# Another order of the dense matmul pieces between the steps of a gated linear-attention kernel

## The chip, the cores and the metric

The kernel runs on one Trainium2 chip, on all eight cores. Each core takes one batch element of eight, [4096, 1024] in float32, with all weights; the cores exchange nothing. The time of a run is that of its slowest core, in microseconds (us). A profile is one profiled execution, and its trace has every instruction of every core; where no core is named, rows are of core 6, the slowest one of the profiled execution.

## The reference

```python
xn = _layernorm(x)                                     # x: [8, 4096, 1024]
q, k, v = xn @ W_q, xn @ W_k, xn @ W_v                 # 16 heads of 64
aK = sigmoid(xn @ Wg_K + bg_K); aC = sigmoid(xn @ Wg_C + bg_C)
# over t, for each head
C_prev = aC[..., None] * C_QV
G   = aK[..., None] * G + k[..., :, None] * (k @ C_prev)[..., None, :]
S_K = aK[..., :, None] * aK[..., None, :] * S_K + k[..., :, None] * k[..., None, :]
C_QV = C_prev + q[..., :, None] * v[..., None, :]
o_t = q @ (S_K @ C_QV - G)
attn = concat(o) @ W_o
h   = gelu(xn @ ternary(W1).T + b1)                    # 4096 wide
y   = x + attn + h @ ternary(W2).T + b2
```

The decays are products over time, so within a chunk they come as exponentials of cumulative sums of log gates.

## The kernel before

The program has two blocks, one behind the other. The first one, A, is the normalization, the attention and the conversion of W1 and W2 to ternary values; the second one, B, is the feed-forward layer. The change is in A alone. B begins when every engine is through with A.

A goes through 32 chunks of 128 rows (`c`). A chunk has eight steps (`s`): steps a, b, c, d of the recurrence for the first half of the heads (s = 0 to 3) and again for the second half (s = 4 to 7). They are short groups of small matmuls with short work on VectorE between them. Between the steps TensorE does *dense pieces*, which prepare the next chunk `n = c + 1` and finish the last one `c - 1`. `gap_units(c, CH)` gives, for each step, the list of the pieces that follow it. The kinds of piece are:

- `g`: one half (512 columns) of a gate's projection, a bias matmul (L416) and eight matmuls of 512 columns (L420, `wgk_sb` for gate K, `wgc_sb` for gate C). ScalarE empties it with an exponential into `e_scr` (L613). When both halves of a gate are there, ScalarE makes `spK` or `spC` of `e_scr` (`softplus`, L632), 1,024 wide. The variable `late` puts that call at the next step, ahead of the evictions there. The first half of gate C writes over `e_scr` and waits for `spK`.
- `cum`: a cumulative sum over the chunk, four matmuls of 128 columns (L429) of one half of `spK` or `spC`. It is the shortest piece, and ScalarE empties it with two exponentials: `EA` and `IAKp` for gate K, `ERKn` and `IRZ` for gate C (L620, L622).
- `v` (L420 with `wv_sb`), `wo` (L443, output product of chunk `c - 1`), `q` and `k` (L401, two chunks at once, so in turn in even and odd chunks): long pieces with one eviction each on ScalarE (`V_tm` L607, `out_sb` L627, `Q_fm`/`K_fm` L604).
- `col`: one matmul of 512 columns (L435) that spreads the last column of decays, which GpSimd writes into `R_sb` when both `cum` of gate K have been emptied (L358). VectorE takes it out (`decay`, `SS`, L751).

All pieces, in one running order, write two PSUM banks in turn (`pD[i % 2]`). Piece i waits until piece i - 2 has been emptied, and nothing else holds a bank. So the order of the pieces also says which eviction a piece waits for. The order is written out by hand in `gap_units`; ScalarE walks through the same lists and does its own part of steps c (`Wn_sb`, L657) and d (`attn`, L664) ahead of the evictions of the step.

`tern_slots` puts one 512 KB slice of W1 or W2 behind steps 1, 2, 6, 7 of an even chunk and 1, 2, 3, 5, 7 of an odd one. On ScalarE that is a pass of absolute values in the first half (L645) and a subtraction in the second (L652), each behind the evictions of its step. The slices come by the queue of SyncE, in turn with transposes of the normalized rows, which wait for `norm` on VectorE (L722).

On VectorE `vector_a` goes through the same steps. `of_k` (L729 to L733) multiplies the decays of gate K into k and q, `of_c` (L738 to L744) those of gate C, `decay` takes out the `col` piece, and step d writes the three parts of the state (`SCG`, L788 to L792).

An *odd chunk* below is a `c` that is odd; its lists prepare an even chunk. The halves of a gate are called K0, K1, C0, C1, for pieces `g` and `cum` alike.

Of the kernel before, what the change touches and what calls it, by code (L numbers as in the profile page):

```python
# [22 lines left out]
def gap_units(c, CH):  # L23

    n = c + 1
    i = c // 2 + 1
    gk = [("g", n, 0, 0), ("g", n, 0, 1)]
    gc = [("g", n, 1, 0), ("g", n, 1, 1)]
    one = [("cum", n, 0, 0), ("v", n, 0), ("cum", n, 0, 1)]
    two = [("cum", n, 1, 0), ("v", n, 1), ("cum", n, 1, 1)]  # L30
    col = [("col", n)]
    wo = [("wo", c - 1, 0), ("wo", c - 1, 1)]
    q = [("q", i, u) for u in range(4)]
    k = [("k", i, u) for u in range(4)]
    if c % 2 == 0:
        gaps = [gk, gc, one, two, wo + col, q[0:2], q[2:3], q[3:4]]
    else:
        gaps = [k[0:2], k[2:4], gk, gc, one, two + col, wo[0:1], wo[1:2]]

    def there(u):  # L40
        if u[0] in ("q", "k"):
            return u[1] < CH // 2
        return 0 <= u[1] < CH

    return [[u for u in g if there(u)] for g in gaps]
# [11 lines left out]
class Dense:  # L57
# [3 lines left out]
    def __init__(self, CH):  # L61
        self.order = first_units()
        for c in range(CH):
            for g in gap_units(c, CH):
                self.order += g
        self.order += [("wo", CH - 1, 0), ("wo", CH - 1, 1)]
        self.at = {u: i for i, u in enumerate(self.order)}
        self.ev = {}
        n = 0
        for u in self.order:  # L70
            n += u[0] != "col"
            self.ev[u] = n
# [8 lines left out]
def build(T=4096):  # L81
# [23 lines left out]
    with contextlib.ExitStack() as ctx:  # L105
# [71 lines left out]
        with contextlib.ExitStack() as ctxA:  # L177
# [54 lines left out]
            def four(ap, n):  # L232
                return ap.rearrange("p (a n) -> p a n", n=n)

            def last(t):
                return t[:, 127:1024:128]

            def of_chunk(t, c):

                return four(t[:, :], 256)[:, :, 128 * (c % 2):128 * (c % 2) + 128]  # L240
# [128 lines left out]
            def tensor_a(e):  # L369
# [209 lines left out]
                for c in range(CH):  # L579
                    gaps = gap_units(c, CH)  # L580
                    for s in range(8):
                        (step_a, step_b, step_c, step_d)[s % 4](c, s // 4)
                        for u in gaps[s]:
                            piece(u)
# [4 lines left out]
            def scalar_a(e):  # L589
# [91 lines left out]
                for c in range(CH):  # L681
                    gaps = gap_units(c, CH)
                    for s in range(8):
                        n = 2 * c + s // 4
                        if s % 4 == 2:
                            step_c(n)
                        elif s % 4 == 3:
                            step_d(n)
                        if late is not None:
                            softplus(late)  # L690
                            late = None
                        for u in gaps[s]:
                            evict(u)
                            if u[0] == "g" and u[3] == 1:
                                late = u
                        if tern_at.get((c, s), 64) < 64:
                            sums(tern_at[(c, s)])
                        elif tern_at.get((c, s), 64) > 64:
                            from_int(tern_at[(c, s)] - 65)
                        if c % 2 == 1 and s in (0, 2) and c + 3 + s // 2 < CH:  # L700
                            rstd(c + 3 + s // 2)
# [4 lines left out]
            def vector_a(e):  # L706
                def stats(cc):
                    xc = x_sb[:, (cc % 2) * D:(cc % 2 + 1) * D]
                    e.wait_ge(q_x[cc % 2], 16 * (cc // 2 + 1))
                    e.bn_stats(lnst[:, 0:6], xc[:, 0:512])  # L710
                    e.bn_stats(lnst[:, 6:12], xc[:, 512:1024]).then_inc(s_bn, 1)
                    e.wait_ge(s_bn, cc + 1)
                    e.bn_aggr(lnkeep[:, 2 * cc:2 * cc + 2], lnst[:, :]).then_inc(s_var, 1)

                def norm(cc):
                    xc = x_sb[:, (cc % 2) * D:(cc % 2 + 1) * D]
                    e.wait_ge(s_rstd, cc + 1)
                    if 0 < cc <= 4:
                        e.wait_ge(s_dense, dense.at[("tp", cc - 1, 1)] + 1)
                    elif cc > 4:  # L720
                        e.wait_ge(q_xn[(cc - 1) % 2], 16 * ((cc - 1) // 2 - 1))
                    e.tensor_scalar(xn_tm[:, :], xc, lnkeep[:, 2 * cc:2 * cc + 1],  # L722
                                    lnkeep[:, 2 * cc + 1:2 * cc + 2],
                                    ALU.subtract, ALU.mult).then_inc(s_xn, 1)

                def of_k(c):
                    w = c % 2
                    e.wait_ge(s_ev, max(dense.ev[("cum", c, 0, 1)], dense.ev[("k", c // 2, 3)]))
                    e.tensor_tensor(four(IAKp[w][:, :], 128), of_chunk(K_fm, c), four(IAKp[w][:, :], 128),  # L729
                                    ALU.mult).then_inc(s_Kp, 1)  # L730
                    e.tensor_tensor(four(Xs[w][:, :], 128), of_chunk(Q_fm, c), four(EA[:, :], 128),
                                    ALU.mult).then_inc(s_X, 1)
                    e.tensor_copy(EAst[w][:, :], last(EA)).then_inc(s_eaL, 1)  # L733

                def of_c(c):
                    w = c % 2
                    e.wait_ge(s_ev, dense.ev[("cum", c, 1, 1)])
                    e.tensor_tensor(four(IRZ[w][:, :], 128), of_chunk(Q_fm, c), four(IRZ[w][:, :], 128),  # L738
                                    ALU.mult).then_inc(s_Z, 1)
                    e.tensor_copy(ERst[w][:, :], last(ERKn[w])).then_inc(s_erL, 1)  # L740
                    e.tensor_tensor(PR[w][:, :], EA[:, :], ERKn[w][:, :], ALU.mult).then_inc(s_PR, 1)
                    e.wait_ge(s_erL, c + 1)
                    e.wait_ge(s_PR, c + 1)
                    e.tensor_tensor(four(ERKn[w][:, :], 128), of_chunk(K_fm, c), four(ERKn[w][:, :], 128),  # L744
                                    ALU.mult).then_inc(s_Kn, 1)

                def decay(c):
                    at = dense.at[("col", c)]
                    e.wait_ge(s_dense, at + 1)
                    e.wait_ge(s_eaL, c + 1)  # L750
                    e.tensor_tensor(four(SS[c % 2][:, :], 64), four(pD[at % 2][:, :], 64),  # L751
                                    EAst[c % 2][:, :].unsqueeze(2).to_broadcast([128, 8, 64]),
                                    ALU.mult).then_inc(s_ss, 1)
# [80 lines left out]
                def tern(c, s):  # L834
                    j = tern_at.get((c, s), 0)
                    if j == 64:
                        thresholds()
                    elif j > 64:
                        if j > 65:
                            clip(j - 66)  # L840
                        to_int(j - 65)
                        if j == 128:
                            clip(63)
# [22 lines left out]
                for c in range(CH):  # L866
                    nxt = c + 1 < CH
                    for s in range(8):
                        (step_a, step_b, step_c, step_d)[s % 4](c, s // 4)
                        if c % 2 == 0:  # L870
                            if s == 3 and nxt:
                                of_k(c + 1)
                            elif s == 5 and nxt:
                                decay(c + 1)
                                of_c(c + 1)
                        else:
                            if s in (0, 2) and c + 3 + s // 2 < CH:
                                stats(c + 3 + s // 2)
                            elif s in (1, 3) and c + 3 + s // 2 < CH:
                                norm(c + 3 + s // 2)  # L880
                            elif s == 5 and nxt:
                                of_k(c + 1)
                            elif s == 6 and nxt:
                                decay(c + 1)
                                of_c(c + 1)
                        tern(c, s)

            with nc.Block() as block:
# [197 lines left out]
```

## Time and profile before

| | us |
|---|---|
| median of 3 runs | 2140.71 (2139.72 to 2145.66) |
| the profiled execution | 2139.94 |
| its span on the slowest core (6) | 2138.4 |
| spans of the eight cores | 2129.2 to 2138.4 |
| A, about | 0 to 1165 |
| B with its weights' way in, about | 1165 to 2138 |

Rows of the timeline give the start in us, the duration in us (of a merged row, the whole), the engine, the line of the kernel, the operation, output and input, and in brackets the idle time of the engine just before and what ended it. Matmuls overlap with one another, so that their cost is the distance between starts. Some matmul records are missing: a piece with x7 had eight.

### The profile page before, as it was taken

To read this page: it belongs to the slowest core of one execution; us is meant where nothing else is said; L and a number is where in the kernel's file an instruction comes from. 1 tells how busy PE (TensorE), PEld (TensorE's weight loads), DVE (VectorE), ACT (ScalarE), POOL (GpSimd) and SP (SyncE) were. 2 spreads that over 40 slices of the span, in tenths; PEclk is the share of its full clock that TensorE was granted. 3 is DMA by queue.
4 is the path that set the end of the run, shared out by engine and by line. 5 is a ranking of instruction groups with operands and counts; after the bars stand their busy time and mean duration, and the time that the engine had idled before them with its cause. 6 is when DMAs were issued, how large, how long until landed. Compare 5 with 4: busy or idle time off the path is not lost.

```text
span 2138.4 us, 46034 instructions; the slowest of 8 cores (2129.2 to 2138.4 us)
## 1 busy us (share of the span) xinstructions
PE 1915.2 (90%) x18208; PEld 1245.0 (58%) x18368; DVE 753.7 (35%) x1307; ACT 892.8 (42%) x1676; POOL 40.0 (2%) x43
## 2 busy tenths in 40 slices
PE   3699989999999989898997169999999999999999
PEld 1466546665556546565564146666666666666665
DVE  2154545555566656666654012111111111111010
ACT  3255665656655665656643022222222222222222
POOL 1000000000000000000000000000000000000000
PEclk9899999999999999999998589999999999999999
DMA  9954445444454556455511991111111111111100
GB/s 177 177 124 109 121 129 144 113 120 128 126 141 142 154 163 183 136 158 157 154 36 41 199 202 62 60 60 51 59 60 60 60 60 60 60 60 60 60 21 21
DMA packets 226056, 225.02 MB, mean 105 GB/s; under 512 B 170260, under 2 KB 170420, under 8 KB 225848
## 3 DMA queue, kind: packets, MB, share of 16 engines
q1 hardware_dynamic: 219464, 208.95, 35.9%
q0 software_dynamic: 6384, 13.11, 3.9%
q8 instruction: 153, 2.51, 0.5%
q14 instruction: 55, 0.45, 0.1%
HBM read 143.38 MB, written 50.33 MB: 91 GB/s over the span
## 4 chain that ended last, share of the span: by engine, by line
PE 77%; ACT 6%; SPq 5%; issue 4%; DMA 4%; DVE 3%; another core or an unknown queue 0%; ACTq 0%; DVEq 0%; POOL 0%; POOLq 0%
PE pD L420 11%; PE pD L991 10%; PE pD L401 10%; PE pU L977 10%; PE pB L977 10%; PE pT L991 5%; PE pS L991 5%; PE pD L443 4%; SPq L944 2%; SPq L941 2%; DMA wgc_sb<-wgc 2%; PE pD L429 2%; ACT spC L632 1%; ACT IAKp L622 1%; DMA wstage<-w 1%
## 5 line engine op out<-in xcount | busy, mean ns | idle before, releaser
L1003 ACT ACTIVATE h_fm<-pU,b_sb 128x256 bf16<-128x256 f32 x256 | 121.3, 474 | 538.8 <-PE pU L977 538.7
L977 PE MATMUL pU<-xnB_fm,W1T 128*128 128x256 bf16 x2048 | 246.2, 274 | 49.8 <-DMA W1T<-w1scr 49.8
L977 PEld LDWEIGHTS pU<-xnB_fm,W1T 128*128 128x128 bf16 x2048 | 201.0, 98 | 77.4 <-issue 50.2
L977 PE MATMUL pB<-xnB_fm,W1T 128*128 128x256 bf16 x2048 | 244.7, 273 | 0.0
L991 PE MATMUL pD<-W2T,h_fm 128*128 128x512 bf16 x1008 | 222.8, 379 | 0.8
L977 PEld LDWEIGHTS pB<-xnB_fm,W1T 128*128 128x128 bf16 x2048 | 200.6, 98 | 23.3
L991 PEld LDWEIGHTS pD<-W2T,h_fm 128*128 128x128 bf16 x1024 | 100.4, 98 | 120.7
L1003 ACT ACTIVATE h_fm<-pB,b_sb 128x256 bf16<-128x256 f32 x256 | 121.3, 474 | 102.4 <-PE pB L977 102.4
L1031 DVE TENSOR_TENSOR outB_sb<-pT,xB_sb 128x512 f32<-128x512 f32 x16 | 11.1, 691 | 356.8 <-PE pT L991 356.8
L613 ACT ACTIVATE e_scr<-pD 128x512 f32<-128x512 f32 x128 | 75.5, 596 | 136.1 <-PE pD L420 133.6
L991 PE MATMUL pT<-W2T,h_fm 128*128 128x512 bf16 x496 | 111.7, 384 | 21.7 <-DMA W2T<-w2scr 20.9
L420 PE MATMUL pD<-wv_sb,xn_fm 128*128 128x512 bf16 x464 | 118.7, 394 | 13.8 <-ACT IAKp L622 8.4
L420 PE MATMUL pD<-wgc_sb,xn_fm 128*128 128x512 bf16 x511 | 124.8, 388 | 5.0 <-issue 2.6
L401 PE MATMUL pD<-xn_fm,wq_sb 128*128 128x256 bf16 x1024 | 121.5, 275 | 3.6 <-ACT out_sb L627 0.9
L756 DVE TENSOR_TENSOR M_sb<-pU,consts_s 128x512 bf16<-128x512 f32 x128 | 82.5, 686 | 117.7 <-PE pU L501 117.7
L401 PE MATMUL pD<-xn_fm,wk_sb 128*128 128x256 bf16 x1024 | 118.8, 275 | 4.9 <-DMA wk_sb<-wk 4.9
L420 PE MATMUL pD<-wgk_sb,xn_fm 128*128 128x512 bf16 x511 | 122.2, 382 | 0.8
L443 PE MATMUL pD<-wo_sb,attn 128*128 128x512 bf16 x495 | 115.3, 381 | 3.2 <-DVE ERKn L744 2.2
L991 PE MATMUL pS<-W2T,h_fm 128*128 128x512 bf16 x496 | 112.3, 379 | 0.8
L401 PEld LDWEIGHTS pD<-xn_fm,wk_sb 128*128 128x128 bf16 x1024 | 98.5, 99 | 19.8 <-issue 5.2
L401 PEld LDWEIGHTS pD<-xn_fm,wq_sb 128*128 128x128 bf16 x1024 | 97.6, 99 | 18.3 <-issue 6.0
L1012 DVE TENSOR_TENSOR xB_sb<-xB_sb,yp_sb 128x1024 f32<-128x1024 f32 x32 | 39.1, 1222 | 195.5 <-DMA yp_sb<-ypart 195.5
(124 smaller groups left out, 2543.3 us busy)
## 6 DMA issues: line engine op xcount, KB each, us to landing
wstage<-w SPq DMA_DIRECT2D x128, 512.0 KB, 4.9
x_sb<-x SPq DMA_DIRECT2D x32, 512.0 KB, 4.7
xB_sb<-x SPq DMA_DIRECT2D x32, 512.0 KB, 4.5
y<-outB_sb SPq DMA_DIRECT2D x32, 512.0 KB, 3.0
xnpart<-xn_fm SPq DMA_DIRECT2D x16, 512.0 KB, 3.5
ypart<-out_sb SPq DMA_DIRECT2D x32, 256.0 KB, 3.0
w1scr<-wout SPq DMA_DIRECT2D x32, 256.0 KB, 4.9
w2scr<-wout SPq DMA_DIRECT2D x32, 256.0 KB, 4.6
```

Source lines behind the costliest of these rows:

```text
L401: mm = e.matmul(out[:, 256 * b:256 * (b + 1)], w[:, D * k + 128 * j:D * k + 128 * (j + 1)], xn_fm[cc % 2][:, 256 * k:256 * (k + 1)], start ...
L420: mm = e.matmul(out[:, :], xn_fm[(cc // 2) % 2][:, at:at + 128], W[n][:, D * k + 512 * h:D * k + 512 * (h + 1)], start=(kind == "v" and k ...
L429: mm = e.matmul(out[:, 128 * j:128 * (j + 1)], sp[g][:, 512 * h + 128 * j:512 * h + 128 * (j + 1)], maski, start=(j == 0), stop=(j == 3), ...
L443: mm = e.matmul(out[:, :], attn[cc % 2][:, 128 * k:128 * (k + 1)], W["wo"][:, D * k + 512 * h:D * k + 512 * (h + 1)], start=(k == 0), stop ...
L613: e.activation(e_scr[:, 512 * h:512 * (h + 1)], src[:, :], AF.Exp, scale=-1.0).then_inc(s_ev, 1)
L756: return e.tensor_tensor(four(dst, 128), four(src[:, :], 128), mask[:, None, :].to_broadcast([128, 4, 128]), ALU.mult)
L941: e.dma_start(W1T[:, FF * d_:FF * (d_ + 1)], dw1s[:, 128 * d_:128 * (d_ + 1)], transpose=True).then_inc(q_w1t, 16)
L944: e.dma_start(W2T[:, D * f_:D * (f_ + 1)], dw2s[:, 128 * f_:128 * (f_ + 1)], transpose=True).then_inc(q_w2t, 16)
L977: mm = e.matmul(out, W1T[:, FF * k + 128 * fc:FF * k + 128 * (fc + 1)], xnB[ti % 2][:, 256 * k:256 * (k + 1)], start=(k == 0), stop=(k == ...
L991: mm = e.matmul(f2_banks[r][:, :], h_fm[:, at:at + 128], W2T[:, D * fc + 512 * (r % 2):D * fc + 512 * (r % 2) + 512], start=(fc == 0), sto ...
L1003: e.activation(h_fm[:, 256 * fc:256 * (fc + 1)], f1_banks[fc % 4][:, 0:256], AF.Gelu, bias=b1_sb[:, fc:fc + 1]).then_inc(s_h, 1)
L1012: e.tensor_tensor(xc, xc, yp_sb[:, (cc % 2) * D:(cc % 2 + 1) * D], ALU.add).then_inc(s_half, 1)
```

## The change

The lists of `gap_units` are written anew, and on VectorE `decay` of an odd chunk moves from step 6 to step 7, behind the state's writes.

```diff
-    one = [("cum", n, 0, 0), ("v", n, 0), ("cum", n, 0, 1)]
-    two = [("cum", n, 1, 0), ("v", n, 1), ("cum", n, 1, 1)]
+    cum = [[("cum", n, g, h) for h in range(2)] for g in range(2)]
+    v = [("v", n, 0), ("v", n, 1)]
...
+    with_gc = [gc[0], cum[0][0], gc[1]]
     if c % 2 == 0:
-        gaps = [gk, gc, one, two, wo + col, q[0:2], q[2:3], q[3:4]]
+        gaps = [gk, with_gc, [v[0], cum[0][1]], [v[1], cum[1][0]], [wo[0], cum[1][1], wo[1]] + col,
+                q[0:2], q[2:3], q[3:4]]
     else:
-        gaps = [k[0:2], k[2:4], gk, gc, one, two + col, wo[0:1], wo[1:2]]
+        gaps = [k[0:2], k[2:4], gk, with_gc, [v[0], cum[0][1]], [cum[1][0], v[1], cum[1][1]],
+                wo[0:1] + col, wo[1:2]]
...
                             elif s == 6 and nxt:
+                                of_c(c + 1)
+                            elif s == 7 and nxt:
                                 decay(c + 1)
-                                of_c(c + 1)
```

Instructions are the same in number and size; ScalarE's evictions and the banks follow the new lists. Three places show it.

TensorE in an odd chunk, from the first half of gate C to step b of the second head group, before:

```order
L416 MATMUL pD<-bias,consts_s 128x512
L420 MATMUL pD<-wgc_sb,xn_fm 128x512 x8
L416 MATMUL pD<-bias,consts_s 128x512
L420 MATMUL pD<-wgc_sb,xn_fm 128x512 x8
L456 MATMUL pU<-Xs,IAKp 128x128 x8
L467 MATMUL pB<-ERKn,IRZ 128x128 x8
L429 MATMUL pD<-consts_s,spK 128x128 x4
L420 MATMUL pD<-wv_sb,xn_fm 128x512 x8
L429 MATMUL pD<-consts_s,spK 128x128 x4
L481 MATMUL pT<-Xs,SCG 64x128 x8
L490 MATMUL pT<-U_sb,Kt 64x128 x8
```

The same place after the change (line numbers are higher by 3):

```order
L419 MATMUL pD<-bias,consts_s 128x512
L423 MATMUL pD<-wgc_sb,xn_fm 128x512 x8
L432 MATMUL pD<-consts_s,spK 128x128 x4
L419 MATMUL pD<-bias,consts_s 128x512
L423 MATMUL pD<-wgc_sb,xn_fm 128x512 x8
L459 MATMUL pU<-Xs,IAKp 128x128 x8
L470 MATMUL pB<-ERKn,IRZ 128x128 x8
L423 MATMUL pD<-wv_sb,xn_fm 128x512 x8
L432 MATMUL pD<-consts_s,spK 128x128 x4
L484 MATMUL pT<-Xs,SCG 64x128 x8
L493 MATMUL pT<-U_sb,Kt 64x128 x8
```

The first cumulative sum has gone from behind step a to between the two halves of gate C, so the second half of gate C now takes the bank of the first half with only the sum between them.

ScalarE at the same place, from `spK` on, before:

```order
L632 ACTIVATE spK<-e_scr,cbias 128x1024
L613 ACTIVATE e_scr<-pD 128x512 x2
L645 ACTIVATE wstage,accm<-wstage 128x1024
L632 ACTIVATE spC<-e_scr,cbias 128x1024
L620 ACTIVATE EA<-pD 128x512
L622 ACTIVATE IAKp<-pD 128x512
L607 ACTIVATE V_tm<-pD 128x512
L620 ACTIVATE EA<-pD 128x512
L622 ACTIVATE IAKp<-pD 128x512
```

After:

```order
L635 ACTIVATE spK<-e_scr,cbias 128x1024
L616 ACTIVATE e_scr<-pD 128x512
L623 ACTIVATE EA<-pD 128x512
L625 ACTIVATE IAKp<-pD 128x512
L616 ACTIVATE e_scr<-pD 128x512
L648 ACTIVATE wstage,accm<-wstage 128x1024
L635 ACTIVATE spC<-e_scr,cbias 128x1024
L610 ACTIVATE V_tm<-pD 128x512
L623 ACTIVATE EA<-pD 128x512
L625 ACTIVATE IAKp<-pD 128x512
```

The two evictions of the first cumulative sum stand ahead of gate C's second eviction, the slice's pass and `spC`, where they stood behind all three.

VectorE in an odd chunk, steps c and d of the second head group, before:

```order
L756 TENSOR_TENSOR M_sb<-pU,consts_s 128x512 x2
L751 TENSOR_TENSOR SS<-pD,EAst 128x512
L738 TENSOR_TENSOR IRZ<-Q_fm,IRZ 128x1024
L740 CAST ERst<-ERKn 128x8
L741 TENSOR_TENSOR PR<-EA,ERKn 128x1024
L744 TENSOR_TENSOR ERKn<-K_fm,ERKn 128x1024
L788 TENSOR_TENSOR SCG<-pB,EAst 128x256
L790 TENSOR_TENSOR SCG<-pS,SS 128x256
L792 TENSOR_TENSOR SCG<-pS,ERst 128x256
```

After:

```order
L759 TENSOR_TENSOR M_sb<-pU,consts_s 128x512 x2
L741 TENSOR_TENSOR IRZ<-Q_fm,IRZ 128x1024
L743 CAST ERst<-ERKn 128x8
L744 TENSOR_TENSOR PR<-EA,ERKn 128x1024
L747 TENSOR_TENSOR ERKn<-K_fm,ERKn 128x1024
L791 TENSOR_TENSOR SCG<-pB,EAst 128x256
L793 TENSOR_TENSOR SCG<-pS,SS 128x256
L795 TENSOR_TENSOR SCG<-pS,ERst 128x256
L754 TENSOR_TENSOR SS<-pD,EAst 128x512
```

`SS`, which empties the bank of the `col` piece, now stands behind the three writes of the state.

## Rows read from the trace of the kernel before

**Rows 1.** The page: span, and busy time, share and instructions of TensorE.

```profile
span 2138.4 us, 46034 instructions; the slowest of 8 cores (2129.2 to 2138.4 us)
...
PE 1915.2 (90%) x18208; PEld 1245.0 (58%) x18368; DVE 753.7 (35%) x1307; ACT 892.8 (42%) x1676; POOL 40.0 (2%) x43
```

**Rows 2.** Waits of TensorE, 60 to 1200 us: total us, times, longest.

```profile
PE pD L429 <- ACT IAKp L622: 46.2, 31, 1.8
PE pD L435 <- ACT V_tm L607: 10.6, 15, 0.7
PE pD L420 <- ACT IAKp L622: 8.4, 15, 0.7
PE pD L429 <- ACT e_scr L613: 5.3, 6, 1.9
```

**Rows 3.** Timeline of TensorE in an odd chunk, gate C to step d.

```profile
413.57 1.89 PE L420 MATMUL pD<-wgc_sb,xn_fm 128*128 128x512 bf16 x8 [0.16 <-issue]
...
417.33 0.40 PE L456 MATMUL pU<-Xs,IAKp 64*128 64x128 bf16 x8
...
421.39 0.38 PE L429 MATMUL pD<-consts_s,spK 128*128 128x128 bf16 x4 [1.26 <-ACT IAKp L622]
421.70 0.41 PE L481 MATMUL pT<-Xs,SCG 64*64 64x128 bf16 x8
...
423.31 1.67 PE L420 MATMUL pD<-wv_sb,xn_fm 128*128 128x512 bf16 x7 [0.53 <-ACT IAKp L622]
...
425.93 0.38 PE L435 MATMUL pD<-R_sb,consts_s 128*128 128x512 bf16 x1 [0.72 <-ACT V_tm L607]
...
428.75 0.25 PE L527 MATMUL pT<-F_sb,SCG 64*64 64x128 bf16 x2
```

**Rows 4.** Timeline of ScalarE in the same chunk.

```profile
414.51 1.14 ACT L632 ACTIVATE spK<-e_scr,cbias 128x1024 bf16<-128x1024 f32 x1
415.74 0.60 ACT L613 ACTIVATE e_scr<-pD 128x512 f32<-128x512 f32 x1
417.50 0.60 ACT L613 ACTIVATE e_scr<-pD 128x512 f32<-128x512 f32 x1 [1.16 <-PE pD L420]
417.99 1.05 ACT L645 ACTIVATE wstage<-wstage 128x1024 f32<-128x1024 f32 x1
...
419.03 1.14 ACT L632 ACTIVATE spC<-e_scr,cbias 128x1024 bf16<-128x1024 f32 x1
420.07 0.58 ACT L620 ACTIVATE EA<-pD 128x512 bf16<-128x512 f32 x1
420.54 0.59 ACT L622 ACTIVATE IAKp<-pD 128x512 bf16<-128x512 f32 x1
```

**Rows 5.** Timeline of TensorE in the even chunk behind it.

```profile
442.55 1.89 PE L420 MATMUL pD<-wv_sb,xn_fm 128*128 128x512 bf16 x7
446.25 0.38 PE L429 MATMUL pD<-consts_s,spK 128*128 128x128 bf16 x4 [1.80 <-ACT IAKp L622]
...
455.23 0.41 PE L481 MATMUL pT<-Xs,SCG 64*64 64x128 bf16 x8
```

**Rows 6.** ScalarE in the even chunk.

```profile
437.82 1.15 ACT L632 ACTIVATE spK<-e_scr,cbias 128x1024 bf16<-128x1024 f32 x1
```

**Rows 7.** ScalarE in the odd chunk in which `spK` comes latest.

```profile
620.56 1.15 ACT L652 ACTIVATE wout<-wstage,cbias 128x1024 bf16<-128x1024 f32 x1 [3.45 <-DMA w1scr<-wout]
...
622.58 1.14 ACT L632 ACTIVATE spK<-e_scr,cbias 128x1024 bf16<-128x1024 f32 x1
```

**Rows 8.** TensorE in that chunk.

```profile
624.66 0.38 PE L429 MATMUL pD<-consts_s,spK 128*128 128x128 bf16 x4 [1.85 <-ACT e_scr L613]
```

**Rows 9.** Windows there: us, busy of engines (records), granted clock, DMA share, GB/s.

```profile
620.00:628.00 8.00, 5.07 (x39) 2.21 (x37) 4.39 (x8) 7.25 (x12) 0.00 (x0) 1.00 0.53 121
628.00:634.00 6.00, 4.94 (x35) 2.47 (x36) 3.87 (x6) 3.11 (x7) 1.06 (x1) 0.72 0.58 148
```

**Rows 10.** VectorE in the odd chunk: the `col` piece and the state.

```profile
427.95 0.68 DVE L751 TENSOR_TENSOR SS<-pD,EAst 128x512 f32<-128x512 f32 x1
...
430.79 0.43 DVE L788 TENSOR_TENSOR SCG<-pB,EAst 128x256 bf16<-128x256 f32 x1
```

**Rows 11.** Waits of TensorE on core 1, 60 to 1150 us.

```profile
PE pD L429 <- ACT e_scr L613: 7.4, 10, 1.7
```

## The prediction

> **What bounds the kernel now.** I read the page first: TensorE is busy 90% of the span [rows 1], so only what it does or waits for can move the time, and the change touches block A alone. Next the waits of TensorE in A [rows 2]: of some 100 us that it waits there, about 65 are of the kind that the change is about, a piece that waits until ScalarE has emptied the bank two pieces back: 46.2 us at cumulative sums, 10.6 us at the `col` piece, and about 8 us at `v`. Last the timelines of one odd and one even chunk, piece by piece. The waits are almost the same in each chunk: in an odd one 1.26, 0.53 and 0.72 us [rows 3], in an even one 1.80 us [rows 5]. Why the 1.26: sum K0 is done early, but ScalarE first has to empty C1, pass over a slice and make `spC`, and only at 420.07 gets to the two exponentials of K0 [rows 4], whose bank sum K1 wants. So it is ScalarE's queue that is late, not the sum's own work. What the change is worth hangs on whether that queue gets shorter, or is met at another piece.
>
> Prices between engines, from these rows: ScalarE begins 0.10 to 0.17 us behind the last matmul of a piece, one eviction takes 0.60 us, two in a row start 0.48 apart, and TensorE goes on 0.25 us behind the end (421.13 to 421.39). A long piece takes 1.73 us between starts, one with its bias 1.95 (413.57 to 417.33 is 1.73 + 0.22 + 1.73 and the switch to a step), a sum 0.22, or 0.31 with a step behind it (421.39 to 421.70).
>
> **The change in an odd chunk.** I count from the start of step a of the second head group, 417.33 [rows 3], and call e the end of `spK` on that scale. Here e is -1.68 (414.51 + 1.14) [rows 4]. C0 leaves TensorE free at -2.04.
>
> (1) Sum K0 now follows C0 and needs `spK`: it starts at e + 0.25, or -2.04 if that is later. Before it had until +0.55, a slack of 2.
>
> (2) C1 takes C0's bank. C0 is emptied behind `spK` (e + 0.10, 0.60 long [rows 4]), so C1 starts at e + 0.95. Before, C1 followed C0 at once. This is a new wait; even without a late `spK` it cannot be less than 0.17 + 0.60 + 0.25 less the sum's 0.22, some 0.8 us. Behind C1 step a comes 2.04 later, at e + 2.99.
>
> (3) From there `spC` ends 2.84 later, as now (417.33 to 420.17 [rows 4]): C1's eviction, the slice's pass and `spC` are in the way as before. What is gone is the pair of exponentials of K0, done during C1. Behind `spC` stand `v`'s eviction, then two for K1: its end is 1.46 behind the end of `spC`, and the second `v`, whose bank that is, starts 0.25 later, at e + 2.99 + 2.84 + 1.46 + 0.25 = e + 7.54. On the way K1 itself waits for nothing (the 1.26 is gone), sum C0 waits about 0.3 and this `v` about 0.7 (before 0.53).
>
> (4) Behind `v`: 1.73, sum C1 0.31, step c 0.68, about 0.1 until `v` is emptied, `wo` 1.73, `col` 0.31. The 0.72 us at `col` is gone, since `wo` stands between. Step d starts at e + 12.42.
>
> Now it starts at 428.75, that is 11.42 [rows 3], or later by what a late `spK` costs now beyond its slack. So this chunk, with e = -1.68, gains 0.7 us, and a chunk breaks even at e = -1.0. I read e in all 15 odd chunks in the same way. It varies since the pass over the slice ahead of `spK` waits for a DMA in nearly each of them; the latest is +1.54 [rows 7]. Two chunks at the end have no slice any more: gain 0.8 each. One is the chunk above. Four lie at -0.97 to -0.56: they lose 0.8 us together. Eight lie at -0.3 or later: there now, too, the lateness is paid (1.85 us in the latest [rows 8], 5.3 us in six of them [rows 2]), so the difference stays at 0.6, 4.7 us together. Sum: 4.7 + 0.8 - 0.7 - 1.6 = +3.3 us with its sign for slower.
>
> **In an even chunk**, counted from its step a at 432.42: `spK` (437.82, 1.15 long [rows 6]) is there before C0 is through, so K0 waits for nothing. C1 waits for C0's eviction as in (2): 0.95. Then `v` and K1 follow without a wait, since K0 was emptied during C1: the 1.80 us [rows 5] is gone. The first `wo` stands close behind the second `v` (0.2 us). The second `wo` takes the bank of the first with only sum C1 between: 0.9 us. Together 2.1 us against 1.8 at K1 and 0.2 at C1 with the seam between them. Step b at 22.7 against 22.81 (455.23) [rows 5]: a gain of 0.1 us, in 16 chunks 1 to 1.5; where C0's eviction begins 0.3 later, as in three of them, a loss of 0.2. I take -1 us.
>
> **VectorE.** `of_c` comes 0.6 us earlier and `SS` some 3 us later. `SS` then ends about 1.6 us behind the last product of step d (three writes 0.33 apart, then 0.60) [rows 10]; on TensorE `wo` and step a, 2.2 us, cover it before the first gate piece of the next chunk takes that bank. Cost nothing; with that cover gone it would be 1.6 us a chunk. GpSimd's `R_sb` has 3 us to spare, and the transposes of SyncE's queue some 11. Nothing there is moved past another DMA. Cost nothing too.
>
> **The clock.** On this core the granted clock falls to 1.2 GHz four times in A, each time right behind the waits of an odd chunk (one is in the second window [rows 9]: 28% of 6 us lost), and each costs 1.7 us. The change moves the idle time: by (1) and (2) e + 2.8 us of it, cut by sum K0, now stands ahead of C1 (1.8 at e = -1, 4.3 at the latest e), and what stands around K1 and C0 shrinks from 1.6 us to 1.0. A single wait of 1.85 did not lower the clock (1.00 in the first window [rows 9]). Bounds: no fall at all, -6.8 us; a fall in each of the eleven odd chunks with e of -0.9 or later, eleven instead of four, +11.9 us. I take one or two more than now, +2 us, since the new stretches are longer than the one that did nothing, but are cut by the sum and lie between dense pieces.
>
> Sum: 3.3 - 1 + 2 = +4.3 us on the profiled execution's 2139.94 (span 2138.4), whose distance from the median of the runs, 0.8 us, I leave on it: 2140.7 + 4.3 = 2145.0. So 65 us of waits go, and about as much comes back in other places.
>
> **Rivals.** (A) *Slower: the clock falls in the odd chunks.* The stretch ahead of C1 is what decides. If it brings a fall in nearly each odd chunk whose `spK` comes late, +11.9 replaces +2: 2155; with half of them 2149. Cores with later transfers have more of these chunks (core 1 waits 7.4 us for `spK` where this one waits 5.3 [rows 11]), and the slowest core counts. For it: four falls behind idle stretches shorter than the new ones. Against: the 1.85 that did nothing. The Trainium skill, in TensorE: Matmul & The Clock Gate, section on psum-queue depth-cycling, says that a kernel which cycles through PSUM banks and so idles for short times between groups of matmuls has its clock swing between the two levels. By that rule this rival would hold, since it is just such waits that the change lengthens in odd chunks; the trace agrees in kind, with 0.72 granted in the second window of [rows 9]. Chance 0.28.
>
> (B) *Slower, ScalarE later still.* If what is ahead of `spK` in an odd chunk comes another 1 us late everywhere, 15 chunks lose 0.6 us: 9 us instead of 3.3, 2151. Nothing in the change delays it. Chance 0.05.
>
> (C) *Faster: transfers in time, the clock stays.* With e near -2 in all odd chunks each gains 0.8 us: -12, even chunks -1, clock -6.8: 2121; with only the clock's part and my 3.3 - 1, 2136, and halfway 2130. Against: e is a matter of DMAs that the change leaves alone. Chance 0.08.
>
> (D) *The waits simply go.* A short piece beside a long one hides its evictions, and the new waits of (2) do not exist: 2140.7 - 65 = 2076. It would need C0 emptied within 0.22 us; one eviction takes 0.60. Chance 0.02.
>
> (E) That the change does not do what it says (waits moved, none removed) is my forecast's own mechanism. Chance of the forecast 0.57.
>
> **Numbers.** 2145.0. About 0.3%, 6.4 us, is what a measurement of this kernel can tell from no change. Within it, 2134.3 to 2147.1: the forecast, 0.57. Slower: A and B, 0.33. Faster: C and D, 0.10. The range takes in the forecast and A and B up to 2157, and stops at 2134, with some 0.15 left out.
>
> **What would show it.** The waits of TensorE: at L429 for `IAKp`, 46 us now, next to nothing; a new one of C1 for `e_scr`, about 0.9 us in each even chunk and 0.5 in each odd one, some 22 us in all; another of sum K0 for `spK` in odd chunks, e + 2.3, some 30 us in all; second `wo` for `out_sb` 0.9 us, 16 times; `v` behind K1 0.7 us, 15 times; `col` none. Odd chunks longer by 0.2 us on average, even ones shorter by 0.1. The granted clock of odd chunks tells A. I am wrong if C1 starts less than 0.5 us behind sum K0, or if falls of the clock are far from five.

## The result, and the profile after

| | before | after |
|---|---|---|
| median, us | 2141.15 (2139.72 to 2145.66, 6 runs) | 2129.93 (2125.15 to 2133.44, 6 runs) |
| profiled execution, us | 2139.94 | 2128.81 |
| spans of the eight cores, us | 2129.2 to 2138.4, mean 2134.3 | 2113.8 to 2127.3, mean 2122.3 |
| slowest core | 6 | 7 |

The ratio is 0.9945, with a 95% interval of 0.9934 to 0.9957: 11 us faster. The forecast was 2145.0 with a range of 2134 to 2157. The sign was wrong. (In some executions one half of the chip runs at a lower granted clock: ratios leave out those that this made more than about 1% longer, medians further below can contain them, and where a *mean core of all executions* is given, it is taken over the halves of the chip that this did not touch.)

The mean core of all executions went from 2135.1 us (the kernel before as it ran beside the experiments) to 2122.2, with standard errors of 0.1 and 0.8. Of these 12.8 us, 2.4 (standard error 0.5) are the clock: one minus the granted clock, times the span, is 63.1 us before and 60.6 after.

The page of the kernel after, core 7, first its span and busy times, as in [rows 1]:

```profile
span 2127.3 us, 46194 instructions; the slowest of 8 cores (2113.8 to 2127.3 us)
...
PE 1930.6 (91%) x18368; PEld 1248.2 (59%) x18368; DVE 754.6 (35%) x1307; ACT 888.8 (42%) x1676; POOL 46.2 (2%) x43
```

Then the waits of TensorE on core 7, 60 to 1200 us (total, times, longest), which answer to [rows 2]:

```profile
PE pD L432 <- ACT spK L635: 20.4, 9, 4.3
PE pD L419 <- ACT e_scr L616: 16.3, 29, 0.9
PE pD L446 <- ACT out_sb L630: 11.6, 15, 0.8
PE pD L423 <- ACT IAKp L625: 7.0, 15, 0.5
...
PE pD L432 <- ACT V_tm L610: 3.6, 15, 0.4
```

The 46.2 us at K1 and the 10.6 at `col` are gone. What stands in their place is what was forecast: C1 behind `e_scr`, the second `wo` behind the first one's eviction, `v` behind `IAKp`, sum C0 behind `V_tm`, and sum K0 behind `spK`. These five rows are 58.9 us on core 7; the four of [rows 2] were 70.5 on core 6.

The timeline of TensorE in an odd chunk of core 7, the same chunk as in [rows 3], here with `spK` in time (start, duration, then in brackets idle before and releaser):

```profile
408.89 0.38 PE L432 MATMUL pD<-consts_s,spK 128*128 128x128 bf16 x4
409.80 0.38 PE L419 MATMUL pD<-bias,consts_s 128*128 128x512 bf16 x1 [0.52 <-ACT e_scr L616]
...
411.83 0.40 PE L459 MATMUL pU<-Xs,IAKp 64*128 64x128 bf16 x8
...
414.12 0.39 PE L432 MATMUL pD<-consts_s,spK 128*128 128x128 bf16 x4
...
415.40 0.38 PE L432 MATMUL pD<-consts_s,spC 128*128 128x128 bf16 x4 [0.21 <-ACT V_tm L610]
416.27 1.89 PE L423 MATMUL pD<-wv_sb,xn_fm 128*128 128x512 bf16 x8 [0.49 <-ACT IAKp L625]
...
420.83 0.38 PE L438 MATMUL pD<-R_sb,consts_s 128*128 128x512 bf16 x1
```

ScalarE in the same stretch, which answers to [rows 4]:

```profile
407.61 1.14 ACT L635 ACTIVATE spK<-e_scr,cbias 128x1024 bf16<-128x1024 f32 x1
409.06 0.60 ACT L616 ACTIVATE e_scr<-pD 128x512 f32<-128x512 f32 x1 [0.31 <-PE pD L423]
409.55 0.59 ACT L623 ACTIVATE EA<-pD 128x512 bf16<-128x512 f32 x1
410.03 0.60 ACT L625 ACTIVATE IAKp<-pD 128x512 bf16<-128x512 f32 x1
...
414.57 0.58 ACT L610 ACTIVATE V_tm<-pD 128x512 bf16<-128x512 f32 x1
415.05 0.59 ACT L623 ACTIVATE EA<-pD 128x512 bf16<-128x512 f32 x1
415.53 0.60 ACT L625 ACTIVATE IAKp<-pD 128x512 bf16<-128x512 f32 x1
```

These rows show how the end of a wait is priced. C0 is emptied at 409.66 and C1's bias matmul starts at 409.80, 0.14 us behind it. `IAKp` ends at 416.13 and `v` starts at 416.27, again 0.14. But sum C0, at 415.40, is 0.25 behind the end of `V_tm` (415.15). The prediction had 0.25 for all of them, from one restart of sum K1 (421.13 to 421.39). From 60 to 1140 us on all eight cores it is 0.14 at C1's bias matmul in 250 of 250 cases, and 0.25 at the second `wo` in 120 of 120; at this `v` it is 0.14 in 90 of 120.

The trace of the kernel before has a restart of the shorter kind too. The `v` of [rows 3] has one record missing (x7), so that it began 0.22 us ahead of the 423.31 shown, at 423.09. ScalarE's eviction there is

```profile
422.36 0.59 ACT L622 ACTIVATE IAKp<-pD 128x512 bf16<-128x512 f32 x1
```

and ends at 422.95, 0.14 us ahead of it.

TensorE in the even chunk behind it, which answers to [rows 5]:

```profile
431.99 0.39 PE L432 MATMUL pD<-consts_s,spK 128*128 128x128 bf16 x4
433.33 0.38 PE L419 MATMUL pD<-bias,consts_s 128*128 128x512 bf16 x1 [0.95 <-ACT e_scr L616]
...
437.78 0.39 PE L432 MATMUL pD<-consts_s,spK 128*128 128x128 bf16 x4
...
445.67 1.89 PE L446 MATMUL pD<-wo_sb,attn 128*128 128x512 bf16 x8 [0.78 <-ACT out_sb L630]
447.39 0.38 PE L438 MATMUL pD<-R_sb,consts_s 128*128 128x512 bf16 x1
```

The 1.80 us at K1 (437.78 now) became 0.95 at C1 and 0.78 at the second `wo`.

**Chunk by chunk.** Every chunk on every core, from the start of one step a to the next, was read from the two traces. Where the clock does not fall, the halves of a chunk are alike on all eight cores:

| us | before | after |
|---|---|---|
| even chunk (first + second half) | 18.46 + 15.07 = 33.53 | 16.91 + 16.42 = 33.33 |
| odd chunk, `spK` in time | 18.94 + 15.09 = 34.03 | 19.99 + 12.98 = 32.97 |

So an even chunk gains 0.20 us and an odd one 1.06, if `spK` is in time. With e as in the prediction (the end of `spK`, counted from 18.94 us behind the start of the odd chunk), each us that `spK` ends later than e = -1.8 is paid in full after the change; before it had slack until about e = -0.4. Break-even is e = -0.75, and the prediction said -1.0.

**The clock.** The granted clock in chunks 1 to 29 (c counted from 0), the steady part, in which falls are counted here and below: before, 27 falls to the lower level on the eight cores, 24 of them right behind K1 and sum C0 of odd chunks and 3 in even chunks, behind the 1.80 us wait at K1. After, 15, all in the first half of odd chunks, around the wait for `spK`; none at the old places. On core 6 one of them is here (windows: us, busy of PE, PEld, DVE, ACT, POOL, granted clock, DMA share, GB/s), beside the two waits that stand there in its timeline:

```profile
600.00:606.00 6.00, 4.43 (x72) 2.45 (x70) 3.06 (x7) 3.62 (x6) 0.00 (x0) 1.00 0.48 189
606.00:612.00 6.00, 5.52 (x34) 2.50 (x35) 1.85 (x4) 3.62 (x7) 0.00 (x0) 0.72 0.86 232
```

```profile
606.18 0.38 PE L432 MATMUL pD<-consts_s,spK 128*128 128x128 bf16 x4 [1.75 <-ACT spK L635]
606.87 0.38 PE L419 MATMUL pD<-bias,consts_s 128*128 128x512 bf16 x1 [0.30 <-ACT e_scr L616]
```

It costs what one cost in [rows 9]: 28% of 6 us, 1.7 us. `spK` ended at 606.04, so that sum K0 too went on 0.14 us behind it.

### The profile page after: what moved, and what is told of

It reads as the page before. It is cut to its first block, busy times and chain, and to the rows that moved or that the text cites. A ratio compares the mean times of both kernels' runs of the same rounds, so it can differ in the third digit from the quotient of the medians.

```text
span 2127.3 us, 46194 instructions; the slowest of 8 cores (2113.8 to 2127.3 us)
## 1 busy us (share of the span) xinstructions
PE 1930.6 (91%) x18368; PEld 1248.2 (59%) x18368; DVE 754.6 (35%) x1307; ACT 888.8 (42%) x1676; POOL 46.2 (2%) x43
## 4 chain that ended last, share of the span: by engine, by line
PE 82%; DMA 5%; SPq 5%; ACT 3%; issue 2%; DVE 1%; another core or an unknown queue 0%; ACTq 0%; POOL 0%; DVEq 0%; POOLq 0%
PE pD L423 14%; PE pD L995 10%; PE pU L981 10%; PE pB L981 10%; PE pD L404 10%; PE pD L446 6%; PE pT L995 5%; PE pS L995 5%; DMA wstage<-w 2%; SPq L945 2%; SPq L948 2%; DMA wgc_sb<-wgc 2%; PE pD L419 1%; PE pU L459 1%; PE pT L530 1%
## 5 line engine op out<-in xcount | busy, mean ns | idle before, releaser
L1035 DVE TENSOR_TENSOR outB_sb<-pT,xB_sb 128x512 f32<-128x512 f32 x16 | 11.1, 691 | 358.6 <-PE pT L995 358.6
L446 PE MATMUL pD<-wo_sb,attn 128*128 128x512 bf16 x512 | 122.1, 382 | 14.3 <-ACT out_sb L630 11.6
```

Source lines behind the costliest of these rows:

```text
L446: mm = e.matmul(out[:, :], attn[cc % 2][:, 128 * k:128 * (k + 1)], W["wo"][:, D * k + 512 * h:D * k + 512 * (h + 1)], start=(k == 0), stop ...
```

## The experiments

Three questions were open behind the result: whether each half of the change brings its part, what the lateness of `spK` costs with either order, and where falls of the clock come from. Ratios are against the kernel before on the same chip, with 95% intervals. Edits are shown against the kernel after, where nothing else is said. Line numbers in some of these kernels are one higher than in the kernel after. Counts of falls, and of the chunk in which they stand, are from one profiled execution of each kernel.

### Each half of the change alone

The even chunks alone (`one` and `two` are again the lists of the kernel before):

```diff
     else:
-        gaps = [k[0:2], k[2:4], gk, with_gc, [v[0], cum[0][1]], [cum[1][0], v[1], cum[1][1]],
-                wo[0:1] + col, wo[1:2]]
+        gaps = [k[0:2], k[2:4], gk, gc, one, two + col, wo[0:1], wo[1:2]]
...
                             elif s == 6 and nxt:
-                                of_c(c + 1)
-                            elif s == 7 and nxt:
                                 decay(c + 1)
+                                of_c(c + 1)
```

> The new lists in even chunks alone; odd chunks and the place of decay as before. Theory (the gain is the bank waits, and it is made in the odd chunks): in the two traces an even chunk goes from 33.53 to 33.33 us, so 16 of them give 3 us: about 2138, and TensorE still waits at the second sum of gate K in odd chunks (1.26 us each) and at the col piece (0.72). Rival (the gain is in the even chunks, where the largest single wait, 1.80 us, is gone): 2130.

Measured: 0.9996 [0.9967, 1.0025], median 2138.06. Even chunks take 33.33 us and odd ones 34.03, as in the table above; one to five falls a core, 24 in all, remain in the odd ones. Sixteen times 0.20 is 3 us, less than this interval can tell from nothing. The mean core of all executions tells more: 2129.6 against 2135.3 us, 5.7 us less (standard error 0.5), of which 1.3 are the clock. So the even lists alone do bring a gain, somewhat more than the chunk times give.

The odd chunks alone:

```diff
     if c % 2 == 0:
-        gaps = [gk, with_gc, [v[0], cum[0][1]], [v[1], cum[1][0]], [wo[0], cum[1][1], wo[1]] + col,
-                q[0:2], q[2:3], q[3:4]]
+        gaps = [gk, gc, one, two, wo + col, q[0:2], q[2:3], q[3:4]]
```

> The new lists in odd chunks alone, with decay moved; even chunks as before. Theory: an odd chunk with spK in time goes from 34.03 to 32.97 us, 15 of them 16 us, of which the late transfers that are now paid in full take back about half: about 2133. Rival (the gain is in the even chunks): 2141.

Measured: 1.0016 [1.0003, 1.0029], median 2147.84. Neither expectation held: this is no faster than before, and by the ratio slower. Without a fall, the chunks are what the table says (odd 32.97, even 33.53), but the clock fell 82 times on the eight cores, where the kernel before had 27 and the one after 15. Of the 82, 53 are in *even* chunks, whose lists are the old ones. On core 1 such a chunk is here, TensorE and then the windows around it:

```profile
446.89 0.38 PE L433 MATMUL pD<-consts_s,spK 128*128 128x128 bf16 x4 [1.80 <-ACT IAKp L626]
```

```profile
440.00:446.00 6.00, 5.09 (x47) 2.43 (x45) 1.29 (x2) 4.15 (x8) 0.00 (x0) 1.00 0.14 28
446.00:452.00 6.00, 5.11 (x74) 3.67 (x75) 2.06 (x5) 4.83 (x10) 1.06 (x1) 0.72 0.16 63
```

The kernel before has the same wait of 1.80 us at the same piece (446.25, [rows 5]), and its window of core 6 reads

```profile
446.00:452.00 6.00, 5.67 (x98) 3.77 (x100) 2.98 (x8) 5.44 (x11) 1.06 (x1) 1.00 0.14 37
```

The same wait leaves the clock alone in one kernel and lowers it in the other. In the two traces the mean of what the clock took on a core rose from 5.8 to 17.7 us; over all executions it is 8.4 us more than before. The late `spK`, now paid in full, takes another 10 (14.4 us a core against 4.1). So the two halves don't add: for the mean core of all executions the even lists bring 5.7 us, the odd ones nothing (0.7 us more than before, standard error 0.9), and both together 12.8. The odd lists need the even ones beside them, which take the 1.80 us wait away.

### What lateness of `spK` costs

A pass of 768 columns on ScalarE ahead of `spK` in odd chunks, whose output nothing reads, in the kernel after and in the one before:

```diff
                         if late is not None:
+                            if c % 2 == 1 and late[2] == 0:
+                                e.activation(dly[:, :], bias[:, 0:768], AF.Copy)
                             softplus(late)
```

> The changed kernel with one more ScalarE pass (768 wide, about 0.75 us, its result is used by nothing) ahead of spK in odd chunks, so that spK comes later by that much. Theory (behind the change every lateness of spK is paid in full): 15 times 0.75, 11 us, and one to three more falls of the clock at 1.7 us: 2143 to 2146. Rival (the new order has room for it): under 2134.

> The kernel before with the same pass ahead of spK in odd chunks. Theory: it has slack until spK ends 0.75 us ahead of step a of the second head group, which about half of the chunks of a slow core have used up, so 4 to 9 us: 2145 to 2150, and less than in the changed kernel. Rival (ScalarE's work ahead of spK costs the same in both): 11 us, 2152.

```profile
410.85 0.84 ACT L695 ACTIVATE dly<-bias 128x768 bf16<-128x768 bf16 x1
411.59 1.14 ACT L636 ACTIVATE spK<-e_scr,cbias 128x1024 bf16<-128x1024 f32 x1
```

The row is of the kernel after with the pass: it puts `spK` 0.74 us later. Measured: after, 0.9997 [0.9986, 1.0007], so 0.52% or 11 us above the kernel after; fifteen times 0.74 is 11.1. Before, 1.0021 [1.0012, 1.0031], 4.5 us. Both are near what the theory said. But the 11 are not lateness alone, part is the clock: in the traces falls went from 15 to 28 with the new order, 2.8 us a core, and from 27 to 20 with the old one, 1.5 us less. The lateness itself, by e in each odd chunk, costs 8.8 us more on the mean core with the new order (20.8 against 12.0) and 4.5 more with the old one (8.6 against 4.1). This shows the slack: the new order pays a late `spK` from e = -1.8 on, and the old one paid half as much for the same pass.

Then the reverse, `spK` in time. The slice pass ahead of `spK` waits for its transfer ([rows 7]), so I moved the slice of step 2 of odd chunks to step 0, in the kernel after and in the one before:

```diff
-    where = [(c, s) for c in range(CH) for s in ((1, 2, 6, 7), (1, 2, 3, 5, 7))[c % 2]]
+    where = [(c, s) for c in range(CH) for s in ((1, 2, 6, 7), (0, 1, 3, 5, 7))[c % 2]]
```

> The changed kernel with the slice pass of odd chunks moved from step 2 to step 0, away from spK. Theory (late transfers ahead of spK cost 9 to 20 us a core, and they feed the falls of the clock): spK ends early in nearly all odd chunks, 10 to 16 us faster than the change, about 2117. Rival (another late step takes the place, the slice now waits in step 0): 2128.

> The kernel before with the same move of the slice. Theory (only lateness beyond the slack was paid, 3 to 8 us a core): about 2135, so that the new order is worth 18 us where spK is in time, against 11 with the late transfers. Rival (lateness cost as much before): 2125.

Measured: after with the slice moved, 0.9844 [0.9800, 0.9889], median 2114.79. Before with it, 0.9969 [0.9934, 1.0003], median 2139.03. TensorE's waits in the first, core 2, 60 to 1200 us, have no row for `spK` any more:

```profile
PE pD L419 <- ACT e_scr L616: 21.4, 31, 0.9
PE pD L446 <- ACT out_sb L630: 11.6, 15, 0.8
```

Nearly every odd first half is 19.99 us, and the steady part has 0 or 1 fall of the clock a core, one in all. In the kernel before with the slice moved there are 40, 33 of them at the old place behind K1 of odd chunks, three to five a core. The first is what the theory said (2117), the second is slower than its 2135, and the rival's 2125 is far off. `spK` in time is worth 15 us with the new order (2129.93 to 2114.79): in the traces 12.0 us of lateness a core and 3.0 of the clock. With the old order it is worth some 2: 4 us of lateness less, but 13 falls more, 2.8 us a core. So the order is worth 24 us (the difference of the two medians) when `spK` is in time, and 11 us when it is not. Some 8 of the 24 are the clock (1 fall against 40), which neither expectation had in its sum.

### The place of `decay`

```diff
                             elif s == 6 and nxt:
-                                of_c(c + 1)
-                            elif s == 7 and nxt:
                                 decay(c + 1)
+                                of_c(c + 1)
```

> The changed kernel with decay of odd chunks back in step 6, ahead of of_c. Theory: the col piece now runs behind the output product, so VectorE waits for it about 2 us into step 6, of_c comes later by that, and the state's writes end some 0.5 to 1 us later than the next chunk can bear: 0 to 8 us, 2130 to 2138. Rival (the place of decay is free): 2130.

Measured: 0.9954 [0.9923, 0.9986] against 0.9945 of the kernel after. The mean core of all executions is 2122.2 us with it and without. The move on VectorE costs or brings nothing that can be told.

### Sum K0 behind the whole gate

```diff
-    with_gc = [gc[0], cum[0][0], gc[1]]
+    with_gc = gc + [cum[0][0]]
```

> The changed kernel with the first sum of gate K behind both halves of gate C, still ahead of the step, in all chunks. Theory (what the change pays is the wait of the second half of gate C for the bank of the first, 0.95 us in an even chunk and spK plus 0.7 in an odd one): both waits go, spK has its slack back, ScalarE makes spC 1 us later, which shows in a wait of about 1 us at the first sum of gate C in odd chunks: even chunks 0.8 us shorter, odd ones 0 to 1.5: 2105 to 2115. Rival (ScalarE's queue is the bound and the wait only moves to the sum of gate C): 2128.

Measured: 0.9865 [0.9822, 0.9908], median 2116.60, just above the 2105 to 2115 expected. C1 follows C0 at once again: both of its waits go, and sum K0 wants `spK` two us later. In the chunk times lateness is paid from e = -0.9 on, where it was -1.8. On core 4 TensorE's waits, 60 to 1200 us, begin with

```profile
PE pD L432 <- ACT V_tm L610: 12.4, 16, 0.8
PE pD L446 <- ACT out_sb L630: 11.6, 15, 0.8
PE pD L423 <- ACT IAKp L625: 7.3, 15, 0.5
PE pD L446 <- ACT V_tm L610: 5.3, 12, 0.5
```

after the one for weights at B's start. The 16.3 us of C1 for `e_scr` are gone, and sum C0 waits 12.4 where it waited 3.6, the first `wo` 5.3. Without a fall, an even and an odd chunk take 65.8 us together against 66.30: 0.4 us less in the even one, where 0.8 was expected, and 0.1 in the odd one. So half of the wait of C1 came back at other pieces. Over 15 pairs that is some 7 us a core; 6 more are lateness that is not paid any longer (12.0 to 5.7), and near 3 the clock (15 falls to 2).

### Why the clock falls in even chunks

Two variants of the kernel with the odd lists alone. The first repeats the matmul of the `col` piece five times more in even chunks, with the same result, to put work ahead of the stretch that falls:

```diff
                         e.wait_ge(s_R, cc + 1)
+                        if cc % 2 == 1:
+                            for _ in range(5):
+                                e.matmul(out[:, :], bones, R_sb[:, :], start=True, stop=True,
+                                         skip_group_check=True)
                         e.matmul(out[:, :], bones, R_sb[:, :], start=True, stop=True,
```

> The new lists in odd chunks alone, as in the second run, and in even chunks the matmul of the col piece done six times in place of once (same result): 5 times 0.22 us, 1.1 us more work of TensorE a pair of chunks, 17 us in all, which brings a pair back to 67.6 us, as long as in the kernel before. Theory (in the second run the clock falls in up to eleven even chunks of a core since, at the pair's length there, the same idle stretch comes up in the same phase again and again): the falls in even chunks go back to the 0 to 3 a core of the kernel before, which gives 8 to 12 us back on the slowest core: 2150 to 2156 in place of the 2165 that 17 us more would give, if not less. Rival (the odd lists ahead of an even chunk make its wait fall, whatever the length): the falls stay, 2163 to 2167.

The second moves the slice of step 2 to step 0 in that kernel, with the line of the diff above.

> The new lists in odd chunks alone, with the slice pass of odd chunks moved from step 2 to step 0, so that every pair is equally long. Theory of the phase: late transfers are gone (10 to 15 us), but pairs of one length keep the falls in even chunks or lose them all together: either 14 or more falls a core, about 2135, or under 4, about 2118. Rival (falls are fed by late transfers): falls fall to the 3 or 4 of the kernel before, 2122 to 2126.

Measured: 1.0086 [1.0051, 1.0122] with the matmuls. Falls in even chunks went from 53 to 27, those in odd ones stayed (29 and 28), and even second halves grew by 0.87 us. With the slice moved, 0.9933 [0.9901, 0.9965]; 28 falls in even chunks, none in odd ones. Both cut the falls in even chunks by half and neither takes them away. For the first, the theory said 0 to 3 a core and its rival that the falls stay; it is between them. For the second, the total of 3.5 a core is what the rival said, but all of it stands in even chunks, so that no reading of the cause written down ahead of the two is borne out in full. The second shows that with `spK` in time the falls of odd chunks go.

### The two gains together

```diff
-    with_gc = [gc[0], cum[0][0], gc[1]]
+    with_gc = gc + [cum[0][0]]
...
-    where = [(c, s) for c in range(CH) for s in ((1, 2, 6, 7), (1, 2, 3, 5, 7))[c % 2]]
+    where = [(c, s) for c in range(CH) for s in ((1, 2, 6, 7), (0, 1, 3, 5, 7))[c % 2]]
```

> The best of the parts together: the new lists, the first sum of gate K behind both halves of gate C, and the slice pass of odd chunks in step 0. In the trace with the sum behind gate C the halves of a pair are 16.25, 16.45 to 16.68, 19.16 and 13.57 to 13.73 us, 65.5 to 65.8 against 66.3 of the change; late spK costs little there (it has its slack back), so the move of the slice adds little: 2110 to 2115. Rival (both gains add up, 14 and 15 us): 2101.

Measured: 0.983 [0.978, 0.988]; the profiled execution took 2103.98, with spans of 2094.2 to 2102.4 (the kernel after: 2113.8 to 2127.3). It is the fastest of all kernels here, and nearer to the rival's 2101 than to the 2110 to 2115 expected. On core 0:

```profile
402.71 0.39 PE L432 MATMUL pD<-consts_s,spK 128*128 128x128 bf16 x4
...
407.35 0.38 PE L432 MATMUL pD<-consts_s,spC 128*128 128x128 bf16 x4 [0.84 <-ACT V_tm L610]
408.22 1.89 PE L423 MATMUL pD<-wv_sb,xn_fm 128*128 128x512 bf16 x8 [0.48 <-ACT IAKp L625]
```

Sum K0 waits for nothing. Odd first halves are 19.16 us in all chunks, even and odd together 65.8, and no fall of the clock is left in the steady part. What is left in it are waits of the same kind, 0.84 and 0.48 us here. That both gains nearly add up fits the 5.7 us of lateness a core that the run with the sum behind the gate still paid.

## Why the prediction was wrong

This is worked out for the mean of the eight cores of the two profiled executions, whose spans fell by 12.1 us, since the slowest core is another one after the change. By the prediction's own rules, with each core's e of the execution before, the mean core was to lose 0.2 us in its odd chunks, gain 1 in the even ones and lose 2 to the clock: +1.2. The gap of some 13 us has four parts:

| step of the prediction | said | measured | worth, us |
|---|---|---|---|
| (2), (3) odd chunk, restart 0.25 us | break-even e = -1.0 | -0.75 | -3.7 |
| even chunk | -0.1 a chunk | -0.20 a chunk | -2 |
| lateness of `spK` | as before | less: 18.5 to 14.0 | -4.3 |
| the clock | one or two more falls, +2 | from 27 to 15 on eight cores, -2.6 | -4.6 |

They come to near 15 us against a gap of 13; 0.5 us of what stands against them lies in the first chunk, the last ones and B, and the rest is not assigned.

- **The waits themselves: right.** K1's 46.2 us and `col`'s went (steps 1 to 4). C1 waits 0.95 us in even chunks and 0.52 in odd ones (said 0.9 and 0.5), the second `wo` 0.78 (0.9), `v` 0.49 (0.7), sum K0 for `spK` 20.4 us in all (some 30). The condition on which the prediction called itself wrong, C1 starting less than 0.5 us behind sum K0, did not occur: it was 0.91 and 0.69 us in the rows above. The other, falls of the clock far from five, did on the mean core, which has two.
- **The restart: mis-sized.** Between the end of ScalarE's eviction and TensorE's next matmul lie 0.14 us at C1, at `v` and at sum K0, and 0.25 at sum C0 and `wo`. In step (2) and step (3) of an odd chunk two of the first kind stand on the path, 0.22 us together: by the terms of the prediction step d comes at e + 12.42, and in the trace at e + 12.17, in 42 of the 50 odd chunks with e later than -1.5 and no fall of the clock. Over 15 odd chunks that is 3.3 of the 3.7 us in the table. In an even chunk C1 has such a restart too, but its wait came out at the 0.95 said; there the second `wo` is shorter (0.78 in place of 0.9), and why is open. The price came from one restart of one piece; bounds for it, taken from other restarts, were missing, though the trace of the kernel before had them.
- **The slack: right in kind.** That `spK` decides, and that its slack is lost, is what the runs with the extra pass show: 11 us against 4.5. Rival C, transfers in time, is what the moved slice makes: 2115 where C said 2121. In the kernel after itself it was true in part. That the measured 2129.93 is the 2130 that C gave for halfway is luck, since the restart is in neither. Added over 15 odd chunks, the time by which `spK` ended behind e = -2 was 18.5 us on the mean core before and 14.0 after; it went from 27.2 to 9.3 on core 1 and from 9.0 to 20.3 on core 7. In the other traces with the slices at their old steps and no pass added it is 18.0 with the old odd lists, and 16.5, 16.4, 15.2 and 14.3 with the new ones. So the new order seems to make part of this fall, but one execution of each kernel, with such spreads between cores, does not show it. The prediction took the lateness of one core in one execution for all later ones, and had C with 0.08.
- **The clock: wrong in sign.** The stretch ahead of C1 is indeed where falls come now, as rival A said (all 15), but in a smaller number (15) than stood at the waits that the change took away (27). On core 6 it was four before and four after, where A had up to eleven. It is no chance of one execution: over all executions the clock takes 2.4 us a core less than before. The prediction counted what the longer stretch adds, and left the falls at the old place in the sum, though the waits behind which they stand go.
- **The Trainium skill**, TensorE: Matmul & The Clock Gate, section on psum-queue depth-cycling, ties swings of the clock to short idle times of a kernel that cycles through PSUM banks. The runs agree in kind: the falls stand behind waits between pieces, and where the longest of these, for `spK` and the 1.80 us at K1, are both gone, hardly one is left (one on eight cores with the slice moved). The number of falls does not follow the length of one wait, as the 1.80 us above shows.
- **Rival B**: not seen. **Rival D**, waits that simply go: refuted by the 0.95 us at C1. **VectorE at nothing**: right, by the run with `decay` back in step 6.

## What to carry to other kernels

When an order of pieces is changed, count slack as well as waits: here the new order took a slack of about 1.4 us (e from -0.4 to -1.8) from one activation, and over half of its worth (13 of 24 us) was lost to late transfers that had cost the old order 4 us, until one slice was moved by two steps. A short piece between two long ones on two banks makes the second long one wait for the first one's eviction (0.5 to 0.95 us here); behind both long ones that wait is gone, and half of it comes back at the pieces behind (0.5 us a pair of chunks gained). Price a restart by the restarts of the same kind of piece, since 0.11 us in each of 30 places was most of the +4.3 us in question here, and test the halves of a change of order together too, since they need not add.

## What was not expected of the hardware

A change in odd chunks alone brought falls of the granted clock in the even chunks, where nothing had been changed: from 3 to 53 on eight cores, always about 15 us behind the chunk's start and behind the same wait of 1.80 us, each costing 1.4 to 1.7 us (a first half of 19.83 in place of 18.46). Work put ahead of it and transfers in time each took away about half of them. What sets in which even chunks the clock falls is open.
